# A mixture-of-experts gate that works on four tiles a step instead of two, with two of its eight high parts made by GpSimd

### What is the reference?

```python
xf = layernorm(x)                                  # 6250 x 256
H = gelu(xf @ W1 + b1)                             # 6250 x 1024
probs = softmax(H @ Wg + bg)                       # 6250 x 8
assign = argmax(probs)
for e in range(8):
    out += where(assign == e, probs[:, e:e+1] * (H @ Wd[e] + bd[e]), 0)
x = x + out
```

### What does the change do?

The gate takes four tiles a step: twelve steps of four and one of one. Matmuls of the hidden units, gelu, high and low parts are 512 columns wide. `hf` becomes a ring of four (`HFR`) where it held all eight parts. The turned rows go through two banks, 4 and 7, half a step each, copied behind `h` 2 and `h` 5; the logits have one bank, 5 (the last tile's go to bank 4). High parts 2 and 5 are made by GpSimd, between the scatters and the copies to `stage`; the other six by ScalarE, none by VectorE. `choose` runs behind `h` 1 of the step two later, `place` behind `h` 0 of the step three later, each over four tiles; the rank matmuls stand behind the step's hidden part, in front of the logits. The gate has buffers and semaphores of its own, and reaches into the memory of the bias `bdB`, whose load moves into `experts`, behind the first pair's row loads; VectorE waits for it behind its first hidden step there.

```diff
-    m.xt_hi, m.xt_lo = take("xt_hi", [P, 2, KC, 2 * P], F16), take("xt_lo", [P, 2, KC, 2 * P], F16)
-    m.hf = take("hf", [P, KH, 2 * P], F32)
-    m.h_hi, m.h_lo = take("h16_hi", [P, 2, KH, 2 * P], F16), take("h16_lo", [P, 2, KH, 2 * P], F16)
-    assert take.next <= m.ring_at
-    m.hidden = hidden_semaphores(m, "hid")
...
+QT, HFR = 4, 4
+POOL_HIGH = (2, 5)
 DVE_HIGH = (1, 4, 6)
...
+    xt_hi, xt_lo = take("q_xt_hi", [P, 2, KC, QT * P], F16), take("q_xt_lo", [P, 2, KC, QT * P], F16)
+    hf = take("q_hf", [P, HFR, QT * P], F32)
+    h_hi, h_lo = take("q_h16_hi", [P, 2, KH, QT * P], F16), take("q_h16_lo", [P, 2, KH, QT * P], F16)
...
+    NPAIR, NQ = -(-NT // 2), -(-NT // QT)
+    TB, LB, LASTB, RB = (4, 7), 5, 4, 6
+    tiles = lambda i: min(QT, NT - QT * i)
...
+        with eng.Fori(2, NQ // 2 - 1) as k:
             step(eng, 2 * k, 0, None)
             step(eng, 2 * k + 1, 1, None)
-        for i in range(NPAIR - 2, NPAIR + 1):
+        for i in range(NQ - 3, NQ):
...
-            sp.dma_start(m.bd[:, :, :].rearrange("p e c -> p (e c)"), bass.AP(a.fbd.tensor, 0, [[0, P], [1, NEXP * C]])).then_inc(m.s_bd, 16)
...
+            def copy(p):
+                if p >= NPAIR:
+                    return
+                n = pair_tiles(p)
+                if p >= 2:
+                    pool.wait_ge(u.tr, p - 1)
+                pool.tensor_copy(stage[:, p % 2, 0:n, :], rows[:, 2 * p:2 * p + n, 0:C]).then_inc(s_stage, 1)
+
+            def high(i, h):
+                wide = tiles(i) * P
+                pool.wait_ge(u.gelu, i * KH + (h + 1 + UB))
+                pool.wait_ge(u.done, i + 1)
+                pool.tensor_scalar(h_hi[:, i % 2, h, 0:wide], hf[:, h % HFR, 0:wide], m.beta[:, h:h + 1], None, ALU.mult).then_inc(u.own, 1)
+
+            def scatter(p):
+                if not 0 <= p < NPAIR:
+                    return
+                pool.wait_ge(s_slot, p // 2 + 1)
+                for t in range(2 * p, 2 * p + pair_tiles(p)):
+                    n = P if t < NT - 1 else LAST
+                    pool.indirect_dma_start(m.sorted_rows, bass.IndirectOffsetOnAxis(ap=slot[:n, t:t + 1], axis=0),
+                                            rows[:n, t, :], None).then_inc(s_scat, 16)
+
+            for p in range(4):
+                copy(p)
+            for i in range(NQ):
+                for half in range(2):
+                    high(i, POOL_HIGH[half])
+                    scatter(2 * (i - 3) + half)
+                    copy(2 * i + (4 + half))
+            for p in range(2 * (NQ - 3), NPAIR):
+                scatter(p)
...
+            def transpose(p, par, ntile):
+                pe.wait_ge(s_stage, p + 1)
+                pe.wait_ge(u.xt, p + 1)
                 for j in range(ntile):
-                    for n, h in enumerate((m.h_hi, m.h_lo)):
+                    for k in range(KC):
+                        last = pe.transpose(m.ps[:, TB[par], k * 2 * P + j * P:k * 2 * P + (j + 1) * P],
+                                            stage[:, par, j, k * P:(k + 1) * P], m.id32[:, :])
+                last.then_inc(u.tr, 1)
...
+            def hidden(i, par, n, between):
+                wide = (QT if n is None else tiles(n)) * P
+                for h in range(KH):
+                    if h == 0:
+                        pe.wait_ge(u.xt, i * 2 + (4 if n is None else 2 + -(-tiles(n) // 2)))
+                    pe.wait_ge(u.gelu, i * KH + (h + 1))
+                    half, at = divmod(h * P, 512)
+                    for q, (w, x) in enumerate(((0, xt_hi), (1, xt_hi), (0, xt_lo))):
+                        for k in range(KC):
+                            last = pe.matmul(m.ps[:, h % UB, 0:wide], m.w1[:, 2 * k + half, w, at:at + P], x[:, par, k, 0:wide],
+                                             start=q == 0 and k == 0, stop=q == 2 and k == KC - 1)
+                    last.then_inc(u.up, 1)
+                    if h in between:
+                        between[h]()
+
+            def logits(i, par, ntile, bank=LB):
+                pe.wait_ge(u.split, i * KH + (KH + HFR))
...
+                    pe.matmul(m.ps[:, RB, j * NEXP:(j + 1) * NEXP], tri[:, :], oh[:, par, j, :], start=True, stop=j == 0)
+                    for b in range(j):
+                        pe.matmul(m.ps[:, RB, j * NEXP:(j + 1) * NEXP], ones16[:, :], oh[:, par, b, :], start=False, stop=b == j - 1)
+                for j in range(ntile):
+                    last = pe.matmul(m.ps[:, RB, QT * NEXP:(QT + 1) * NEXP], ones16[:, :], oh[:, par, j, :], start=j == 0, stop=j == ntile - 1)
...
+                for half in range(to_come(n)):
+                    ntile = 2 if n is None else min(2, tiles(n + 1) - 2 * half)
+                    between[1 + 3 * half] = lambda half=half, ntile=ntile: transpose(2 * i + (2 + half), half, ntile)
+                hidden(i, par, n, between)
+                if n is None or n >= 2:
+                    ranks(i - 2, par, QT, n)
                 if n is None or n >= 1:
-                    logits(pe, i - 1, 1 - par, 2)
+                    logits(i - 1, 1 - par, QT)
...
+            def xt_high(p, i, par, half, ntile):
+                act.wait_ge(u.tr, p + 1)
+                act.wait_ge(u.up, i * KH + KH)
+                act.activation(xt_hi[transposed(par, half, ntile)],
+                               m.ps[:, TB[half], :].rearrange("p (k n) -> p k n", k=KC)[:, :, 0:ntile * P], ACT.Copy).then_inc(u.xthi, 1)
...
+                def high(h):
+                    if h in POOL_HIGH:
+                        return
+                    act.wait_ge(u.gelu, i * KH + (h + 1 + UB))
+                    act.activation(h_hi[:, par, h, 0:wide], hf[:, h % HFR, 0:wide], ACT.Copy, scale=m.beta[:, h:h + 1]).then_inc(u.hi, 1)
+
+                for h in range(KH):
+                    act.wait_ge(u.up, i * KH + (h + 1 + 2 * KH))
+                    act.wait_ge(u.split, i * KH + (h + 1))
+                    act.activation(hf[:, h % HFR, 0:wide], m.ps[:, h % UB, 0:wide], ACT.Gelu, bias=m.b1f[:, h:h + 1],
+                                   scale=m.unscale[:, 0:1]).then_inc(u.gelu, 1)
+                    if h == 0:
+                        act.wait_ge(u.done, i + 1)
+                    else:
+                        high(h - 1)
+                    if h in (2, 5) and (h - 2) // 3 < to_come(n):
+                        half = (h - 2) // 3
+                        xt_high(2 * i + (2 + half), i + 1, 1 - par, half, 2 if n is None else min(2, tiles(n + 1) - 2 * half))
+                high(KH - 1)
...
+                highs = 0
+                for h in range(KH):
+                    if h in POOL_HIGH:
+                        dve.wait_ge(u.own, i * len(POOL_HIGH) + (POOL_HIGH.index(h) + 1))
+                    else:
+                        highs += 1
+                        dve.wait_ge(u.hi, i * (KH - len(POOL_HIGH)) + highs)
+                    dve.scalar_tensor_tensor(h_lo[:, par, h, 0:wide], hf[:, h % HFR, 0:wide], m.beta[:, h:h + 1], h_hi[:, par, h, 0:wide],
+                                             ALU.mult, ALU.subtract).then_inc(u.split, 1)
+                    if h in (2, 5) and (h - 2) // 3 < to_come(n):
+                        half = (h - 2) // 3
+                        xt_low(2 * i + (2 + half), 1 - par, half, 2 if n is None else min(2, tiles(n + 1) - 2 * half))
+                    if h == 0 and (n is None or n >= 3):
+                        place(dve, i - 3, 1 - par, QT)
+                    if h == 1 and (n is None or n >= 2):
+                        choose(dve, i - 2, par, QT)
...
+            for i in range(NQ - 2, NQ):
+                choose(dve, i, i % 2, tiles(i), LB if i < NQ - 1 else LASTB)
+                place(dve, i - 1, (i - 1) % 2, tiles(i - 1))
+            place(dve, NQ - 1, (NQ - 1) % 2, tiles(NQ - 1))
...
+                if i == 0:
+                    sp.dma_start(bd[:, :, :].rearrange("p e c -> p (e c)"), bass.AP(a.fbd.tensor, 0, [[0, P], [1, NEXP * C]])).then_inc(s_bd, 16)
...
+            act.sem_inc(u.gelu, UB)
...
+            dve_ahead(dve, u)
             dve.sem_inc(s_y, 2)
             dve.sem_inc(s_out, 2)
-            dve.wait_ge(s_bd, 16)
...
+            dve.wait_ge(s_bd, 16)
```

More of the change, by code:

```diff
@@ L2064, in _ @@
+            for i in range(NQ - 2, NQ):
+                ranks(i, i % 2, tiles(i), i)
             pe.wait_ge(s_prob, 1)
@@ L2134, in _ @@
+            for half in range(2):
+                xt_low(half, 0, half, 2)
             steps(dve, step)
[L2135 to L2138 removed]
+            for i in range(NQ - 2, NQ):
+                choose(dve, i, i % 2, tiles(i), LB if i < NQ - 1 else LASTB)
+                place(dve, i - 1, (i - 1) % 2, tiles(i - 1))
+            place(dve, NQ - 1, (NQ - 1) % 2, tiles(NQ - 1))
@@ L2178, in experts @@
     pr = take("prob_rows", [P, 2, 2, 1], F32)
-    bd = m.bd
     y = take("y", [P, 2, 2, C], F32)
     assert take.next <= m.ff_at
-    u = m.hidden
-    u.first = -(-NT // 2)
+    take = Place(m, m.ff_at + 8192)
```

(8 more changed lines are left out.)

127 lines of the change are left out of this document (50 added, 77 removed).

### Where does the old version spend its time?

One profiled execution on the slowest core, in us unless ns is written; L12 is line 12 of the kernel. 1 busy time (PEld: TensorE's weight loads), 2 busy tenths in 40 slices (PEclk: granted clock), 3 DMA queues, 4 the chain that ended last, 5 costly groups with the idle time before them and its releaser, 6 DMA issues. The chain is left out here.

```text
span 1832.5 us, 36589 instructions
## 1 busy us (share of the span) xinstructions
PE 1572.5 (86%) x11144; PEld 1180.6 (64%) x11145; DVE 1157.9 (63%) x4362; ACT 959.6 (52%) x1958; POOL 963.9 (53%) x1040
## 2 busy tenths in 40 slices
PE   0229999999999898999999999966888839999996
PEld 0216666666666797856655565655777738998995
DVE  6588888788787477712333444246889956566663
ACT  0555555555555456623443222137988827667773
POOL 5727677777777103377777777712133232333332
PEclk9999999999999998999999999988999959999998
DMA  7646566666566101498999999646400021111110
GB/s 242 176 153 214 191 208 210 209 210 209 201 206 200 57 0 41 171 324 306 311 312 320 318 333 330 225 154 228 154 35 32 33 79 32 50 42 46 52 46 14
DMA packets 152578, 305.72 MB, mean 167 GB/s; under 512 B 26115, under 2 KB 108005, under 8 KB 144654
## 3 DMA queue, kind: packets, MB, share of 16 engines
q1 hardware_dynamic: 104370, 191.99, 30.0%
q0 software_dynamic: 41744, 105.90, 18.3%
q10 hardware_dynamic: 6348, 6.40, 1.1%
HBM read 212.02 MB, written 99.68 MB: 170 GB/s over the span
## 5 line engine op out<-in xcount | busy, mean ns | idle before, releaser
L1164 POOL DMA_INDIRECT grows<-table_dram,gsrc x680 | 657.8, 967 | 246.2 <-issue 215.2
L1098 PE MATMUL ps<-table,adj 128*128 128x512 f16 x2842 | 706.1, 381 | 4.2 <-PEq L1309 4.2
L1098 PEld LDWEIGHTS ps<-table,adj 128*128 128x128 f16 x2842 | 389.6, 142 | 166.2 <-issue 8.2
L855 ACT ACTIVATE adj<-ps 128x490 f16<-128x490 f32 (+1 forms) x390 | 223.5, 573 | 179.0 <-PE ps L840 174.6
L1862 ACT ACTIVATE hf<-ps,b1f,unscale 128x256 f32<-128x256 f32 (+1 forms) x424 | 234.0, 562 | 117.4 <-PE ps L1833 102.2
L1833 PE MATMUL ps<-xt_hi,fw_parts 128*128 128x256 f16 (+1 forms) x1696 | 255.8, 274 | 5.5 <-DVE xt_lo L1876 5.3
L827 DVE TENSOR_SCALAR oh_k<-iota_k,keyrem 128x246 f16<-128x246 f16 x780 | 237.8, 309 | 0.0
L1894 DVE SCALAR_TENSOR_TENSOR h_lo<-hf,beta,h_hi 128x256 f16<-128x256 f32 (+1 forms) x424 | 190.1, 481 | 68.9 <-ACT h_hi L1857 63.2
L826 DVE TENSOR_SCALAR oh_r<-iota_r,keyrem 128x128 f16<-128x128 f16 x780 | 214.1, 277 | 25.8 <-PE ps L840 20.8
L1047 PE MATMUL ps<-grows,oh_g 128*128 128x512 f16 x680 | 166.5, 379 | 18.2 <-DMA grows<-table_dram,gsrc 18.2
L1833 PEld LDWEIGHTS ps<-xt_hi,fw_parts 128*128 128x128 f16 x1696 | 162.8, 99 | 26.0 <-DVE xt_lo L1876 5.4
(11 more groups left out here) (353 smaller groups left out, 2222.1 us busy)
## 6 DMA issues: line engine op xcount, KB each, us to landing
adj_dram<-adj SPq DMA_DIRECT2D x30, 1568.0 KB, 6.2
adj<-adj_dram SPq DMA_DIRECT2D x30, 1568.0 KB, 8.5
cv_raw<-fwd SPq DMA_DIRECT2D x64, 256.0 KB, 5.3
table_dram<-table SPq DMA_DIRECT2D x13, 896.0 KB, 4.1
grows<-table_dram,gsrc POOLq DMA_INDIRECT x680
wd_dram<-cv_parts SPq DMA_DIRECT2D x32, 256.0 KB, 5.2
...
```

The costliest lines, as they stand in the source:

```text
L855: act.activation(m.adj[:, q % 3, d0:d0 + wide, :].rearrange("r d c -> r (d c)"), m.ps[:, n % 3, 0:wide * NT], ACT.Copy).then_inc(a.s_adj, 1)
L1098: last = pe.matmul(acc, adj[:, :, c], table[:, c, :], start=c == 0, stop=c == NT - 1)
L1164: pool.indirect_dma_start(m.grows[:, n % GR, j, :], None, m.table_dram, bass.IndirectOffsetOnAxis(ap=m.gsrc[:, g, part * BT + j:part * BT ...
```

### How fast was the old version?

| | us |
|---|---|
| median of three runs | 1837.3 (1831.63 to 1837.44) |
| the profiled execution | 1834.3 |
| its span | 1832.5 |
| TensorE busy | 1572.5 (86%) |
| VectorE busy | 1157.9 (63%) |
| ScalarE busy | 959.6 (52%) |
| GpSimd busy | 963.9 (53%) |

### What was predicted before the run?

VectorE was taken to bound the gate; at a new beat of 13.8 us per four tiles, 1834.3 - 26.3 for the gate + 0.3 for the bias load gave 1808.3, stated as 1809 us, range 1802 to 1827.

### Faster or slower?

New time over old: 0.985, so faster.

| | before | after |
|---|---|---|
| median of the runs, us | 1836.6 (1831.6 to 1837.4) | 1807.8 (1807.0 to 1808.7) |
| the profiled execution, us | 1834.3 | 1807.0 |
| its span, us | 1832.5 | 1805.3 |
| gate, first hidden matmul to `padi`, us | 208.2 | 178.7 |
| `padi` to the experts' first row load, us | 14.3 | 18.7 |

The ratio after to before is 0.985, with an interval from 0.983 to 0.987: 28.8 us less by the medians. The forecast was 1809, in a range from 1802 to 1827.

The account below looks back on a forecast made before the run.

Parts of the forecast that it names:

- What bounds the gate: Gate, steady part: VectorE's work was said to fill the whole beat of 8.05 us per two tiles.
- TensorE 13.3 a quad: Gate, a step of four tiles: TensorE's matmuls and transposes were summed to 13.3 us.
- VectorE: Gate, VectorE's work per four tiles: claimed to fall from 16.1 to 9.85 us, with `choose` and `place` run once.
- rival (c): Gate, VectorE's wide step: cost grows in proportion to width, beat 17.6 us, time 1846 us; chance 0.02.
- ScalarE: Gate, gelu and scaled copies per four tiles: 10.1 us of work on ScalarE, no bound.
- GpSimd's high part: Gate, two per four-tile step on GpSimd: 0.8 us each, between 0.63 and 1.19, fitting while under 1.2.
- rival (d): Gate, GpSimd's high part is dear and fully blocks VectorE: at 1.8 us each, 1848 us; chance 0.05.
- The chain, 12.9 + 0.9 = 13.8: Gate, loop through VectorE to the second `xt_lo`: 12.9 us plus three shared-port meetings, 13.8 us per four tiles.
- Rival (a): Gate: TensorE takes over cleanly, port meetings under 0.4 us, beat 13.3 us, time 1803 us; chance 0.27.
- Head and tail: Gate's first and last steps around ten beats: 43.85 us plus 10 beats, 181.9 us in all, 26.3 less.
- Behind the gate: Gate's end: SyncE's stores follow unchanged, GpSimd's last scatters land at 26 us, ahead of SyncE's chain; no cost.
- The bias load: Experts' start: moving the 1 MB load there was put at 0.3 us on the path, ends 0 and 3.

Follow-up runs that it names:

- the run with pairs and GpSimd's high parts: Kernel before, still two tiles a step, with the gate's high parts 2 and 5 made by GpSimd: 1820.7 us, ratio 0.993.
- `xt_lo` first: Kernel after, with the second `xt_lo` issued ahead of `h_lo` 5 on VectorE, not behind it: 1805.1 us, ratio 0.984.
- the run with VectorE's high parts: Kernel after, with high parts 2 and 5 made by VectorE instead of GpSimd: 1830.9 us, ratio 0.998.

### Why was the prediction right, step by step?

**What bounds the gate.** Right: the run with pairs and GpSimd's high parts moved the beat by 0.7 us for 1.15 of VectorE's work. The remainder went to the copy, beside which one `h_lo` a pair takes 0.83 to 0.91 us instead of 0.48 (no `h_lo` begins near the start of a high part there), and to TensorE, which still waits 10.3 us for `slot` where it waited 22.7 (18 times in either, from 1316 to 1450 and to 1464 us).

**TensorE 13.3 a quad.** Measured 13.35 busy, and 13.2 where nothing holds it; logits 1.62 as forecast. **VectorE.** `choose` 2.10 (forecast 2.25), `place` 1.14 (1.12), `h_lo` 0.75 with 0.67 to the next (0.66). Fixed cost per instruction, taken from the earlier trace rows, was the right model; rival (c) is out. **ScalarE.** Gelu 0.778 (0.79), scaled copy 0.709 (0.708), busy 84.97 us of 110, 10.7 a beat (10.1).

**GpSimd's high part** is the term that was mis-sized: 1.56 us, not 0.8, and above the upper bound of 1.19. The prediction took the copy as the nearest row because both have one tensor input. The runs give three widths of it: 0.60 us for 128 columns, 0.92 for 256, 1.56 for 512, that is 0.28 + 2.5 ns a column, where the copy needs 0.63 for 512. By the prediction's own last sentence (wrong if it were over 1.2 us, if `h_lo` were often over 1 us, or if gelu waited for `h_lo`) this should have sunk it, and all three signs came: in a step `h_lo` 2, 3 and 7 took 1.23, 1.16 and 1.50 us, and gelu waited for `h_lo` 0.5 us in seven steps. The first two of these `h_lo` are the 0.9 us that the sum had; `h_lo` 7 and gelu's waits cost nothing, since with `xt_lo` first both are still there and the beat is 13.2. The long high part cost little, for two reasons. The half step of GpSimd grew to 5.1 us, but it isn't tied to one half: 69.4 us of 110 are busy, and 35.0 are waiting for gelu. And the blocking that was to make a long high part dear took place only behind its start, for 0.47 us: `h_lo` 1 at 1378.03 began 0.61 us after a high part and ran its 0.74 beside it. With rival (d)'s full blocking, 12.9 + 2 x 1.56 + 1.26 is 17.3 us a beat; seen were 13.83. The Trainium skill, page "SBUF — State Buffer", section "Who interferes with whom", makes the shared port an exclusive lock; for this pair of instructions the trace bears it out only for the first 0.47 of 1.56 us, and the measurement decides.

**The chain, 12.9 + 0.9 = 13.8.** Measured 13.83, with 0.48 at `h_lo` 2, 0.41 at `h_lo` 3 and nothing at the end of `place` (1.14 us also where no high part is near it, in the run with VectorE's high parts). So the sum and two of three places were right. The price per meeting came from one row of another stage, where a cast of 0.61 us starts 0.04 us ahead and costs 0.44; that fits the start of a high part, which costs 0.41 at 0.06. That three meetings at 0.3 and two at 0.45 give the same 0.9 is in part luck. Rival (a), 13.3, was what the order of one instruction decided: it holds with `xt_lo` first.

**Head and tail.** The gate was forecast at 181.9 and took 178.7; 0.55 of the difference is the later start, which the sum counted and the measured stretch doesn't contain. The first step ran 14.6 (forecast 14.4). Of the ten steps that were given p only seven had it: the first with ranks, which has no `place`, took 13.3 (1303.35 to 1316.64), step 10, which copies one tile, 13.25 (1413.34 to 1426.59), and the one that turns a single tile 12.56 (1426.59 to 1439.15). Together that is 1.7 us less than in the sum. The tail was 15.3 (1439.15 to 1454.44), not 16.4, because both `choose`, the three `place` and the last step itself were each priced a little high.

**Behind the gate is the step that failed.** The prediction said that SyncE's stores start from `padi` and follow unchanged, and that the last nine scatters land ahead of SyncE's chain, which "needs some 14 us". But what the load waited for in those 14 us was GpSimd's last scatter: the load comes 5.4 us behind its landing in both kernels, and in the kernel after SyncE's last store, by its timeline, ends at 1464.93, 8 us ahead of the first row load. The wider step issues that scatter 5 us later behind `padi`, since nine are queued from 1450.46 on, 1.27 us apart. The scatter's own time was roughly right (landed 26 us after the last step's start was forecast, 28.6 measured). But the prediction held its landing against the load, as if nothing lay between the two, and put those 5.4 us at nothing. The price was 4.4 us. It stood against 3.2 by which the gate was shorter than forecast, and 1.9 that varied ahead of the gate, so that the time ended at 1807.8 against 1809: part of the closeness is luck.

**The bias load.** 0.3 forecast, a wait of 0.54 and 0.55 of the experts' length measured.
